# Where the expert weights are fetched in a six-layer hybrid kernel: in a block of their own, or inside the block of the third norm

## The edit

The block at L1922 goes. Its content becomes the extra of norm l, so that SyncE issues the three DMAs in the same block in which the other engines compute norm l. norm_stage gets a parameter to hand it on; layernorm_stage already has it. Nothing else is different: the same DMAs, tiles, semaphore and addresses.

```diff
-def norm_stage(nc, m, tag):
+def norm_stage(nc, m, tag, extra=None):
 
     def piece(u):
         return m.normed[:, u * (BANK // P):(u + 1) * (BANK // P), :]
-    layernorm_stage(nc, m, piece, tag)
+    layernorm_stage(nc, m, piece, tag, extra)
...
                 m.ex_w1, m.ex_w2 = sb("ex_w1", [C + 1, EXPERTS, HIDDEN]), sb("ex_w2", [P, EXPERTS, HT, C])
-                with nc.Block() as block:
+
+                def expert_weights(block, out_ok, n):
                     @block.sync
                     def _(sp):
                         expert_load(nc, m, ins, sp)
-                norm_stage(nc, m, "l")
+
+                norm_stage(nc, m, "l", expert_weights)
                 linear_attention_stage(nc, m)
                 norm_stage(nc, m, "e")
                 expert_stage(nc, m, ins, out)
```

## What the kernel has to compute

```python
t = t + _L2_attn_ref(_ln_t(t), ...)          # norm "w", windowed attention
t = t + _L2_ffn_ref(_ln_t(t), ...)           # norm "s", spectral filters
t = t + _L3_attn_ref(_ln_t(t), ...)          # norm "l", linear attention
t = t + _L3_ffn_ref(_ln_t(t), gate_w, gate_b, weight1, weight2)   # norm "e", experts

def _L3_ffn_ref(x, gate_w, gate_b, weight1, weight2):
    ...                                      # each expert pools its top 8 tokens of each image
    h = gelu(einsum('ebd,edh->ebh', h, weight1))   # weight1: 32 x 65 x 256
    out = einsum('ebh,eho->ebo', h, weight2)       # weight2: 32 x 257 x 64
    ...                                      # and adds its answer back to these tokens
```

## Baseline

| what | us |
|---|---|
| median of 3 executions | 1565.22 (1564.79 to 1565.55) |
| the profiled execution, its own time | 1562.97 |
| its span, first to last instruction | 1561.1 |
| TensorE busy | 1425.2 (91%) |
| VectorE busy | 677.2 (43%) |
| ScalarE busy | 599.9 (38%) |
| mean granted TensorE clock | 0.951 of full speed |

### Its profile

One profiled execution on the slowest core, in us unless ns is written; L12 is line 12 of the kernel. 1 busy time (PEld: TensorE's weight loads), 2 busy tenths in 40 slices (PEclk: granted clock), 3 DMA queues, 4 the chain that ended last, 5 costly groups with the idle time before them and its releaser, 6 DMA issues. The chain is left out here.

```text
span 1561.1 us, 26273 instructions
## 1 busy us (share of the span) xinstructions
PE 1425.2 (91%) x9794; PEld 971.7 (62%) x9794; DVE 677.2 (43%) x977; ACT 599.9 (38%) x1029; POOL 138.5 (9%) x251
## 2 busy tenths in 40 slices
PE   8999978889887999999889999999999999958767
PEld 5323367778777999999855555555555555536554
DVE  4971141121135777777543333333233333336652
ACT  3987632235773434434342222222222222223340
POOL 4000049100001111111000000000000000003000
PEclk9879969999998999999989999999999999979977
DMA  4900000000023000000000000000000000040001
GB/s 103 108 1 1 1 3 0 0 0 0 0 102 114 0 0 0 0 0 0 1 1 0 0 0 0 0 0 0 0 0 0 0 0 0 0 108 1 0 1 55
DMA packets 34275, 23.49 MB, mean 15 GB/s; under 512 B 24654, under 2 KB 28782, under 8 KB 34238
## 3 DMA queue, kind: packets, MB, share of 16 engines
q1 hardware_dynamic: 33853, 21.92, 6.3%
q10 hardware_dynamic: 384, 1.07, 0.3%
HBM read 20.80 MB, written 2.18 MB: 15 GB/s over the span
## 5 line engine op out<-in xcount | busy, mean ns | idle before, releaser
L1101 PE MATMUL sp_f<-hankel,sp_ut 128*128 x2304 | 420.9, 344 | 0.0
L1101 PEld LDWEIGHTS sp_f<-hankel,sp_ut 128*128 128x128 f16 x2304 | 222.8, 98 | 216.7 <-issue 27.5
L1140 ACT COPY sp_sums<-sp_f 64x1023 f32<-64x1023 f32 x128 | 129.0, 1008 | 427.6 <-PE sp_f L1101 427.6
L1163 DVE COPY sp_sums<-sp_f 64x1024 f32<-64x1024 f32 x128 | 155.3, 1213 | 91.8 <-PE sp_f L1101 91.8
L1161 DVE COPY sp_mix<-mix 128x512 f32 x64 | 27.4, 427 | 281.6 <-PE sp_f L1101 281.6
L1112 PE MATMUL sp_o<-sp_sums,sp_mix 128*64 128x128 f32 (+2 forms) x1024 | 123.6, 392 | 0.0
L504 PE MATMUL convv<-runningv,toeplitz 128*128 128x128 f32 x610 | 85.7, 287 | 15.2 <-DVE runningv L521 15.2
L504 PEld LDWEIGHTS convv<-runningv,toeplitz 128*128 128x128 f32 x610 | 74.2, 191 | 26.7 <-DVE runningv L521 26.7
L504 PE MATMUL convh<-runningh,toeplitz 128*128 128x128 f32 x610 | 83.0, 282 | 3.9 <-DVE runningh L521 1.0
L1112 PEld LDWEIGHTS sp_o<-sp_sums,sp_mix 128*64 128x64 f32 x1024 | 63.3, 134 | 37.4 <-issue 15.5
L504 PEld LDWEIGHTS convh<-runningh,toeplitz 128*128 128x128 f32 x610 | 73.0, 189 | 11.3 <-DVE runningh L521 10.0
(11 more groups left out here) (310 smaller groups left out, 1953.0 us busy)
## 6 DMA issues: line engine op xcount, KB each, us to landing
hankel<-phi_rows SPq DMA_DIRECT2D x32, 256.0 KB, 6.2
ex_w<-in_L_ffn_weight SPq DMA_DIRECT2D x1, 2080.0 KB
m_plus<-in_L_ffn_M_phi_plus SPq DMA_DIRECT2D x2, 1024.0 KB, 13.7
m_minus<-in_L_ffn_M_phi_minus SPq DMA_DIRECT2D x2, 1024.0 KB, 16.1
out<-x SPq DMA_DIRECT2D x8, 256.0 KB, 3.3
x<-in_x ACTq DMA_DIRECT2D x2, 512.0 KB, 7.8
x<-in_x SPq DMA_DIRECT2D x2, 512.0 KB, 9.2
ar<-in_L_ffn_M_u SPq DMA_DIRECT2D x2, 192.0 KB, 3.4
```

The source lines that it names most:

```text
L1101: mm = nc.tensor.matmul(f_ps[b][:, lo:(half + 1) * BANK], ut[:, hu, b, i, :, :].rearrange("p a c -> p (a c)"), m.hankel[:, hf, ds(j * 2 + ...
L1140: nc.scalar.copy(sums[n][HALF[1], b, 1:T], f_ps[b][HALF[1], 0:T - 1]).then_inc(f_act, 1)
L1163: nc.vector.tensor_copy(sums[n][HALF[0], b, :], f_ps[b][HALF[0], :]).then_inc(f_dve, 1)
```

## Measured

Faster: a run takes 1.1% less time than it did.

The changed kernel took 1547.09 us in the median of 4 executions (1546.60 to 1548.44); the kernel before, 1565.01 (4 executions, 1564.03 to 1565.55). The ratio is 0.9888 with a 95% interval of 0.987 to 0.9905: 17.9 us less. Forecast were 1548.0 and a range of 1547.0 to 1550.3. Measured once more later (e10), the same kernel took 1548.89 (1546.10 to 1551.29) against 1564.12, ratio 0.990 (0.9885 to 0.9915), so 15.2 us less; its executions spread more there.

The account below looks back on a forecast made before the run. Blocks end by their slowest engine; before norm l that was SyncE's DMA issue. Next block at max(1394.94 by SyncE, 1394.86 by the norm) instead of 1412.23: 17.3 us, taken as 17.2, so 1565.22 becomes 1548.0; range 1547.0 to 1550.3.

Parts of the forecast that it names:

- The hole is SyncE's issue, not a landing or the block: Before norm l, no compute engine works from 1379.05 to 1394.95 us while SyncE issues three DMAs; weights are read at 1528.7.
- Norm l starts 15.91 us earlier: With the block at L1922 gone, norm l starts 0.33 us after VectorE's last spectral addition, at 1379.10 instead of 1395.01.
- SyncE ends the block; 17.29 us earlier: Norm l's block ends by SyncE's issue, so the next begins at 1394.94 instead of 1412.23; chance 0.63.
- the other case: Rival: the norm ends norm l's block, taking 16.96 us if the clock falls as long; gain 15.9, 1549.3 us; chance 0.16.
- The norm's length: Norm l was to take 15.5 us instead of 16.96; 14.69 at the upper clock throughout, from norm e less its table load.
- a short fall of the clock: TensorE's clock drops some 1.5 us into norm l after 3.3 us idle, costing 0.8 us, half of norm w's 1.6.
- Traffic costs the norm nothing: Weight transfers beside norm l were costed at nothing, with bounds of 0 and 1.5 us on the issue; disturbance rival 0.12.
- The load of instructions comes at about 1393.6, into full traffic: A 16 KB instruction load at about 1410.9 moves to about 1393.6, beside full weight traffic; cost taken as 0.
- the 0.75 us: Upper bound on waiting for the instruction load beside full traffic; counted in full, gain 16.5 instead of 17.3 us.
- the 14.63 us of the earlier trace rows: Duration of SyncE's second and third DMA issues, 1379.69 to 1394.32, taken to stay the same beside norm l.
- The median: Gain of 17.2 us carried to the median of the whole kernel: 1565.22 to 1548.0 us.
- the profiled execution's 2.25 us of distance: The kernel before's median lay 2.25 us above its profiled execution; nothing in the removed hole was said to depend on it.

Follow-up runs that it names:

- e10: Second run of the changed kernel, with nothing altered in it; 1548.89 us against the kernel before's 1564.12, ratio 0.990.
- e5: Kernel before, own block kept with only weight1's DMA in it, weight2's two DMAs moved to linear attention's block; 1547.94 us against 1563.25, ratio 0.9909.
- e2: All three DMAs issued in linear attention's block, with an empty block where the kernel before had its own one; 1548.94 us against the kernel before's 1563.25.
- e9: Changed kernel plus 11 identity matmuls ending TensorE's list in the spectral stage, to keep it busy before norm l; 1550.66 us against the kernel before's 1564.95.
- e3: Changed kernel with weight2's two halves fetched once more into a spare tile, five DMAs in all; 1553.58 us, one execution, against the kernel before's 1564.95.
- e7: Changed kernel with weight2's two DMAs issued ahead of weight1's, all in norm l's block; 1544.40 us against the kernel before's 1564.95, ratio 0.9872.
- e11: Second run of the changed kernel with weight2's DMAs issued ahead of weight1's; 1545.03 us against the kernel before's 1564.12, ratio 0.9889.
- e1: Changed kernel with all three DMAs issued in linear attention's block, none in norm l's; 1544.42 us against the kernel before's 1563.25, ratio 0.9883.
- e8: All three DMAs in linear attention's block, plus 11 identity matmuls ending TensorE's list in the spectral stage; 1544.66 us against the kernel before's 1564.12, ratio 0.9878.
- e6: Kernel before, own block kept, with weight2's two DMAs issued ahead of weight1's; 1554.81 us against 1564.95, ratio 0.9941.
- e12: Second run of the program with all three DMAs in linear attention's block; 1548.68 us against the kernel before's 1564.12, ratio 0.9895.
- e4: Changed kernel with only weight2's two DMAs in norm l's block, weight1's moved to linear attention's; 1548.10 us, one execution, against the kernel before's 1563.25.

## Review

### Why the prediction was right, step by step

*The hole is SyncE's issue, not a landing or the block.* Right: e5 (4.11 us of idle time with 2080 KB in the block), e2 (0.33 us for an empty block).

*Norm l starts 15.91 us earlier.* Measured from the addition, 16.24 - 0.31 = 15.93.

*SyncE ends the block; 17.29 us earlier.* The structure was right for the changed kernel's trace, and e9 and e3 show it. Of the 0.32 us missing to the measured 16.97, 0.29 are the issue itself, which took 15.57 us in place of 15.28, and the rest is in the meeting's terms (0.65 from the last issue to the memset, against 0.62). With e10 the other case also occurred, for which 0.16 had been given; one trace each is too little for a chance, but the two lie nearer together than 0.63 to 0.16. In the block it moved the time by 0.6 us.

*The norm's length.* 14.69 us was worked out for the upper clock; the runs show 14.95, so taking norm e and subtracting its whole table load was 0.26 too low: norm e took 15.97, which leaves 1.02 of the load's 1.28 us for its chain. 15.5 was forecast with a short fall of the clock; it was 15.66. That the fall is worth up to 1.6 us was about right: 14.95 to 16.50 over the runs in which the norm starts 0.3 us behind the addition, the last with a second fall at its end (e10).

*Traffic costs the norm nothing.* Right: 14.95 us with it (e7, e9, e11), 14.95 and 14.94 without (e1, e8).

*The load of instructions comes at about 1393.6, into full traffic.* Wrong for this trace, without consequence: in the changed kernel's trace it came at about 1400.5, when the traffic was nearly over, and took 2.2% of 16 engines over 3 us, 1.06 us.

```profile
q8 instruction: 1, 0.02, 2.2%
```

In e10 a load did fall into full traffic (between 1395 and 1396, at 293 GB/s) and took 9.2% of 16 engines over 1 us, 1.47 us; in e7, at 187 GB/s, one took 1.12. Linear attention was 65.11 and 64.87 us long after them, against 65.01 in the kernel before, so the 0.75 us did not appear. Whether any of these loads follows a jump no row tells, so the rule named from the Trainium skill ("Runtime: NRT & Kernel Launch", section "Instruction fetch mechanics"), that a jump outside the loaded pages stalls until the fetch has landed, was not put to the test.

*What was not seen.* The forecast took the 14.63 us of the earlier trace rows as a given. Most of it was the price of an order, weight2 behind weight1: in the other one all three issues take 8.1 to 8.2 us (e6, e7, e11).

*The median.* 17.2 was forecast, 17.9 measured, of which 17.0 lie in this block by the traces; the second measurement gave 15.2. The step that carried the profiled execution's 2.25 us of distance over to the median did not hold: in the changed kernel the profiled execution is 0.2 us above the median, and it took 1547.32, not the 1545.8 of the sum. Nearly all of that is the 1.15 us of the stages ahead and the 0.2 missing in the block. The mechanism and its size are shown in the block; that the median came within 0.9 us of the forecast is in part luck, since e1 and e12, one and the same program, have medians 4.3 us apart, and the whole range was 3.3 us wide.

### What to carry to other kernels

A block lasts as long as its slowest engine, and an engine that only issues DMAs is one of them: look for how long the issue holds its sequencer, not for when the data lands (here 15.3 us of issue made the hole, and the weights were first read more than 130 us later). Put long issues beside work that needs none of the data and is longer than they are; where both are about equal, the gain is already all but complete, and the next microsecond has to come off both. Where an issue is long, try the order of the issues early, since it costs nothing to try; here the transfer that drained slowly was best put last (8.2 us of issue in place of 15.3).

### What the runs showed of the hardware

An issue of the same shape took from 0.77 us (the first of e6) to 10.97 (the last of e9), according to what was queued ahead. weight1 moved more slowly than weight2: alone, it ran at 176 to 181 GB/s (e5, beside the norm), weight2 at 266 to 286 (e4). The first row is e5's, the second e4's; share and rate stand last.

```profile
1387.00:1389.00 2.00, 2.00 (x18) 1.93 (x19) 1.93 (x6) 1.80 (x5) 0.00 (x0) 1.00 0.89 177
```

```profile
1387.00:1389.00 2.00, 2.00 (x20) 2.00 (x19) 1.97 (x5) 1.93 (x6) 0.00 (x0) 1.00 0.98 286
```

weight1 goes to 65 partitions, weight2 to 128; whether that is the cause was not tried. And a stretch of 3.3 us in which TensorE idles may or may not bring the clock down: after 3.27 or 3.28 us of it, e1, e7 and e11 kept the upper clock through the norm, while the changed kernel, e3, e4, e10 and e12 fell to the lower one for 3.4 us, 1.0 to 1.4 us into the norm. Where it fell, the norm took 15.65 to 16.50 us in place of 14.95.
